# Final row sums with buffers of their own, loaded in three sets, and one flag that guards a full repeat

### Which function is being tuned?

```python
x = x + gnn(layernorm(x), adj)        # four masked score maps, sigmoid, alpha @ h, + bias
h = layernorm(x)
probs = softmax(h @ gate_w + gate_b)
top_probs, top_idx = top_k(probs, 2); top_probs /= sum(top_probs)
h1, h2 = h @ w1[e], h @ w2[e]                     # 16 experts, hidden 256
expert_out = (silu(h1) * h2) @ w3[e]
x = x + sum over the two chosen experts of expert_out * top_prob
```

### What was edited?

The sums are divided into three sets: groups 0 to 10, one every fourth tile from tile 184; groups 11 to 22, one every second tile from tile 240; groups 23 to 31, after the tile loop. The loads of the last set wait for 264 of the 271 tiles to be stored instead of all. There are ten load buffers (two new ones, the rest reused) and eight buffers for sums, so `xall` is only read. For each set VectorE computes whether its rows are complete (for the last set: that the list holds at most 264 tiles that are not empty). The branches are gone: where a set isn't complete, its loads read a spare block of rows instead (the row index is a loaded value), and after the last sum one flag decides whether all 32 groups are done again.

```diff
+NEAR, NEAR_COVER, NEAR_STEP = 11, 20, 4
+NEAR_FROM = TPG * (NEAR_COVER + 1) + RING
-EARLY = 20
-COVER = 27
-FIRST_SUM = TPG * (COVER + 1) + TPG
+EARLY, COVER, FIRST_SUM, SUM_STEP = 23, 27, 240, 2
+STORED = 264
...
+        LAST_ROWS = (4, 5, 6, 7, 8, 9, 0, 1, 2, 3)
+        def rows_of(i):
+            if i >= GROUPS:
+                return i % 4
+            if i >= EARLY:
+                return LAST_ROWS[i - EARLY]
+            return 4 + i % 2 if i < NEAR else (i - NEAR) % 4
+        def total_of(i):
+            return i % 2 if i < NEAR else (i - NEAR) % 8
+        def sum_at(q):
+            g, off = divmod(q - NEAR_FROM, NEAR_STEP)
+            if not off and 0 <= g < NEAR:
+                return g
+            g, off = divmod(q - FIRST_SUM, SUM_STEP)
+            if not off and 0 <= g < EARLY - NEAR:
+                return g + NEAR
+            return None
...
+            def load_y(i):
+                tier = (i >= NEAR) + (i >= EARLY)
+                if i in (0, NEAR, EARLY):
+                    sp.wait_ge(s_known[tier], KNOWN[tier])
+                if i == 0:
+                    sp.wait_ge(s_spare, 16)
+                used = uses(rows_of, i)
+                if used:
+                    sp.wait_ge(s_a2, used[-1] + 1)
+                r, g = rows_of(i), i % GROUPS
+                if i < GROUPS:
+                    g = sp.value_load(source[0:1, g:g + 1], min_val=0, max_val=SPARE)
                 sp.dma_start(yin[r]..., y_g[:, bass.ds(g, 1), :]...).then_inc(s_yin[r], 16)
...
             for r in range(YRING):
+                sp.wait_ge(s_y[r], 16 * (STORED // YRING))
+            for g in range(EARLY, GROUPS):
+                load_y(g)
+            for r in range(YRING):
                 last = max(t for t in range(TILES) if t % YRING == r)
                 sp.wait_ge(s_y[r], 16 * (last // YRING + 1))
-            with sp.If(held[0] == 0):
-                ...
-            with sp.Fori(EARLY // 4, GROUPS // 4) as t:
-                for r in range(4):
-                    sp.wait_ge(s_a2, t * 4 + (r - 3))
-                    load_y(t * 4 + r, r)
+            sp.wait_ge(s_complete, 1)
+            held = sp.value_load(complete[0:1, 0:1], min_val=0, max_val=1)
+            with sp.If(held == 0):
+                for i in range(GROUPS, 2 * GROUPS):
+                    load_y(i)
...
-                v.tensor_tensor(xv, xv, yin[r][:, :, 0, :], ALU.add).then_inc(s_a2, 1)
+                v.tensor_tensor(total[k], xv, yin[r][:, :, 0, :], ALU.add).then_inc(s_a2, 1)
...
+            def settle(n, last):
+                first, end = (0, NEAR, EARLY, GROUPS)[n:n + 2]
+                ...
+                    v.scalar_tensor_tensor(over[:, :], listed[:, :], -float(P), ends[:, (end - 1) * E:end * E],
+                                           ALU.mult, ALU.add).then_inc(known, 1)
+                    v.tensor_reduce(left[:, n:n + 1], over[:, :], X, ALU.max)
+                else:
+                    dve.wait_ge(s_li, GROUPS * LI)
+                    v.tensor_single_scalar(left[:, n:n + 1], tailf[:, :], -float(STORED), ALU.add)
+                ...
+                v.tensor_single_scalar(source[:, first:end], source_f[:, first:end], float(SPARE), ALU.add).then_inc(known, 1)
+                if n == 2:
+                    v.tensor_reduce(complete[:, :], full_rows[:, :], X, ALU.min).then_inc(s_complete, 1)
```

More of the change, by code:

```diff
@@ L19 @@
 XS_ROWS = DUMMY + E * P
-Y_ROWS = 2 * TOKENS + 2 * E * P
+Y_ROWS = 2 * TOKENS + 2 * E * P + 2 * GB * P
+SPARE = (2 * TOKENS + 2 * E * P) // (2 * GB * P)
 ROW = D + 2
@@ L127, in build @@
         over = sb("over", [1, E])
-        early = sb("early", [1, 1], I32)
-        earlyf = sb("earlyf", [1, 1])
+        listed = sb("listed", [1, E])
+        left = sb("left", [1, 3])
+        full_rows = sb("full_rows", [1, 3])
+        complete = sb("complete", [1, 1], I32)
+        source_f = sb("source_f", [1, GROUPS])
+        source = sb("source", [1, GROUPS], I32)
+        own_rows = [sb(f"own_rows{b}", [P, 2 * GB * D]) for b in range(2)]
+        own_sum = [sb(f"own_sum{b}", [P, GB * D]) for b in range(2)]
         tiles = sb("tiles", [1, 2, LIST], I32)
@@ L202, in build @@
         s_apart = sem("waits_taken_apart")
-        s_early = sem("early_sums_decided")
-        s_yin = [sem(f"y_loaded{r}") for r in range(4)]
+        s_known = [sem(f"rows_known{n}") for n in range(3)]
+        s_complete = sem("completeness_known")
+        s_spare = sem("spare_rows_stored")
+        s_yin = [sem(f"y_loaded{r}") for r in range(10)]
         s_a1 = sem("first_sum")
         s_a2 = sem("second_sum")
-        s_out = [sem(f"out_stored{r}") for r in range(4)]
+        s_out = [sem(f"out_stored{r}") for r in range(8)]
         block = ctx.enter_context(nc.Block())
@@ L313, in has, with uses @@
             return not isinstance(s, int) or 0 <= 2 * TPG * s + c < TILES
+        KNOWN = (7, 7, 4)
+        LAST_ROWS = (4, 5, 6, 7, 8, 9, 0, 1, 2, 3)
[7 more added lines that the diff above has]
+            return i % 2 if i < NEAR else (i - NEAR) % 8
+        def uses(of, i):
+            return [j for j in range(i) if of(j) == of(i)]
+        def sum_at(q):
[6 more added lines that the diff above has]
+            return None
         def tile(s, c):
@@ L330, in build @@
         scv = sc[:, :, :].rearrange("p k n -> p (k n)")
+        padr = padx[:, :, :].rearrange("p e r -> p (e r)")
         yin = [v_.rearrange("p (g c d) -> p g c d", g=GB, c=2)
-               for v_ in (scv[:, 0:1024], scv[:, 1024:2048], sel_lk[:, :], al_h2T[:, :])]
+               for v_ in (scv[:, 0:1024], scv[:, 1024:2048], sel_lk[:, :], al_h2T[:, :], own_rows[0][:, :], own_rows[1][:, :],
+                          hx[0][:, 0:1024], hx[1][:, 0:1024], padr[:, 0:1024], padr[:, 1024:2048])]
+        total = [v_.rearrange("p (g d) -> p g d", g=GB)
+                 for v_ in (own_sum[0][:, :], own_sum[1][:, :], hN[0][:, :], hN[1][:, :], hT[:, :], pen[:, 0:GB * D],
+                           adji[0][:, 0:GB * D].bitcast(F32), adji[1][:, 0:GB * D].bitcast(F32))]
         hxv = [h[:, :].rearrange("p (c g r) -> p c g r", c=2, r=ROW) for h in hx]
@@ L344, in load_adj @@
                              adj[:, bass.ds(u * GB, GB), :]).then_inc(s_adj[b], 16)
-            held = []
-            y_g = y[0:2 * TOKENS, :].rearrange("(u p r) d -> p u (r d)", p=P, r=2 * GB)
-            def load_y(g, r):
+            y_g = y[:, :].rearrange("(u p r) d -> p u (r d)", p=P, r=2 * GB)
+            def load_y(i):
[10 more added lines that the diff above has]
+                    g = sp.value_load(source[0:1, g:g + 1], min_val=0, max_val=SPARE)
                 sp.dma_start(yin[r].rearrange("p g c d -> p (g c d)"), y_g[:, bass.ds(g, 1), :].rearrange("p u r -> p (u r)")).then_inc(s_yin[r], 16)
@@ L359, in early_load @@
                     sp.wait_ge(s_lg, GROUPS)
[L360 to L371, removed]
+                    for r in range(YRING):
+                        sp.wait_ge(s_y[r], 16 * (TPG * (COVER + 1) // YRING))
+                g = sum_at(q)
+                if g is not None:
+                    load_y(g)
             load_x(0, 0)
@@ L410, in body @@
                         load_weights(u)
+                    if isinstance(s, int) and u == WPARTS:
+                        sp.dma_start(y_g[:, SPARE:SPARE + 1, :].rearrange("p u r -> p (u r)"), padr[:, 0:2 * GB * D]).then_inc(s_spare, 16)
                 if step == "F" and has(s, c):
@@ L436, in _ @@
             for r in range(YRING):
+                sp.wait_ge(s_y[r], 16 * (STORED // YRING))
+            for g in range(EARLY, GROUPS):
+                load_y(g)
+            for r in range(YRING):
                 last = max(t for t in range(TILES) if t % YRING == r)
                 sp.wait_ge(s_y[r], 16 * (last // YRING + 1))
-            with sp.If(held[0] == 0):
-                for r in range(4):
-                    load_y(r, r)
-                with sp.Fori(1, EARLY // 4) as t:
-                    for r in range(4):
-                        sp.wait_ge(s_a2, t * 4 + (r - 3))
-                        load_y(t * 4 + r, r)
-            with sp.Fori(EARLY // 4, GROUPS // 4) as t:
-                for r in range(4):
-                    sp.wait_ge(s_a2, t * 4 + (r - 3))
-                    load_y(t * 4 + r, r)
+            sp.wait_ge(s_complete, 1)
[3 more added lines that the diff above has]
+                    load_y(i)
         @block.gpsimd
@@ L677, in _, with store @@
         def _(act):
[L679 to L683, removed]
+            def store(i):
+                act.wait_ge(s_a2, i + 1)
+                g, r = i % GROUPS, total_of(i)
+                act.dma_start(out[:, bass.ds(g * GB, GB), :], total[r]).then_inc(s_out[r], 16)
             def early_store(q):
[L687 to L694, removed]
+                g = sum_at(q - 4)
+                if g is not None:
+                    store(g)
             def scaled(k):
@@ L784, in _ @@
             program(act, body)
```

(72 more changed lines are left out.)

### What did one profiled run look like?

How to read it: one execution, slowest core, us unless ns; L and a number is a source line. 1 busy time by engine, 2 the same in 40 slices (tenths; PEclk the granted TensorE clock), 3 DMA queues, 4 the chain that set the end, 5 groups by cost and what they waited for, 6 DMA issues and landing times.

```text
span 786.8 us, 23371 instructions
## 1 busy us (share of the span) xinstructions
PE 700.7 (89%) x4739; PEld 546.4 (69%) x4740; DVE 597.2 (76%) x2815; ACT 591.7 (75%) x1426; POOL 525.5 (67%) x555
## 2 busy tenths in 40 slices
PE   4777799999999999999999999999999987499920
PEld 3766677778777877777877777777777665366610
DVE  6798898888888888888888888888887652166636
ACT  4666788888888888888888888888888754277720
POOL 3045557777777777777777777777777777666630
PEclk9898999999999999999999999999999998799975
DMA  5842333333333333333333333333322222599959
GB/s 142 304 162 65 93 96 109 107 106 110 106 104 107 104 103 106 100 104 102 104 99 103 89 106 93 104 103 107 94 81 80 83 79 82 191 297 300 320 184 360
DMA packets 78751, 104.06 MB, mean 132 GB/s; under 512 B 15856, under 2 KB 52720, under 8 KB 78048
## 3 DMA queue, kind: packets, MB, share of 16 engines
q1 hardware_dynamic: 57072, 59.06, 26.4%
q0 software_dynamic: 17008, 35.90, 13.6%
q10 hardware_dynamic: 4608, 8.39, 2.8%
HBM read 57.97 MB, written 45.32 MB: 131 GB/s over the span
## 4 chain that ended last, share of the span: by engine, by line
PE 62%; POOL 10%; issue 9%; DMA 4%; DVE 2%; SPq 0%; POOLq 0%; ACT 0%; DVEq 0%
PE bH L658 22%; PE bO L669 12%; PE bE L552 10%; PE bXH L650 6%; POOL expert_rows L516 5%; POOL dispatched L502 4%; PE bXH L646 4%; PE bE L568 2%; PE bR L588 2%; DMA al_h2T<-expert_rows 1%; PE bT L540 1%; PE bE L580 1%; DMA xg<-dispatched 1%; DMA sel_lk<-expert_rows 1%; DMA expert_rows<-yo,xg 1%
## 5 line engine op out<-in xcount | busy, mean ns | idle before, releaser
L516 POOL DMA_INDIRECT expert_rows<-yo,xg x271 | 270.4, 998 | 100.4 <-issue 76.3
L502 POOL DMA_INDIRECT dispatched<-hx,slot x256 | 248.2, 969 | 129.7 <-issue 82.9
L658 PE MATMUL bH<-w,xh 128*128 x542 | 280.4, 599 | 0.3 <-issue 0.3
L669 PEld LDWEIGHTS bO<-w3s,xh 128*128 128x128 f32 x1084 | 162.6, 192 | 137.4 <-issue 136.5
L1100 DVE TENSOR_TENSOR hid<-sl,bH 128x256 f32<-128x256 f32 x271 | 112.0, 414 | 98.8 <-ACT sl L770 89.8
L669 PE MATMUL bO<-w3s,xh 128*128 x1084 | 167.6, 278 | 1.9 <-ACT yo L774 1.5
L770 ACT ACTIVATE sl<-bH 128x256 f32<-128x256 f32 x271 | 103.5, 382 | 65.6 <-PE bH L658 62.9
L766 ACT ACTIVATE xh<-bXH 128x384 f32<-128x384 f32 (+1 forms) x274 | 131.9, 481 | 25.8 <-PE bXH L650 18.4
L552 PE MATMUL bE<-sc,hT 128*128 128x128 f32 x1024 | 139.1, 283 | 8.4 <-ACT sc L697 4.0
L552 PEld LDWEIGHTS bE<-sc,hT 128*128 128x128 f32 x1024 | 128.4, 198 | 11.5 <-issue 6.0
L774 ACT ACTIVATE yo<-bO,xg 128x128 f32<-128x128 f32 x271 | 99.5, 367 | 30.2 <-DMA expert_rows<-yo,xg 8.3
(11 more groups left out here) (127 smaller groups left out, 855.2 us busy)
## 6 DMA issues: line engine op xcount, KB each, us to landing
xg<-dispatched SPq DMA_DIRECT2D x271, 65.0 KB
xall<-in_x SPq DMA_DIRECT2D x32, 256.0 KB
adji<-in_adj_t SPq DMA_DIRECT2D x32, 256.0 KB
sc<-expert_rows SPq DMA_DIRECT2D x16, 512.0 KB
out_x<-xall ACTq DMA_DIRECT2D x32, 256.0 KB, 5.0
expert_rows<-yo,xg POOLq DMA_INDIRECT x271
w<-in_w SPq DMA_DIRECT2D x4, 1024.0 KB, 7.1
dispatched<-hx,slot POOLq DMA_INDIRECT x256, 2.3
```

The source lines that it names most:

```text
L502: nc.gpsimd.indirect_dma_start(out=xs[:, :], out_offset=bass.IndirectOffsetOnAxis(ap=slot[b][:, n:n + 1], axis=0), in_=hx[b][:, n * ROW:(n ...
L516: nc.gpsimd.indirect_dma_start(out=y[:, :], out_offset=bass.IndirectOffsetOnAxis(ap=xg[o % RING][:, D:D + 1].bitcast(U32), axis=0), in_=yo ...
L658: nc.tensor.matmul(bH[h_ % 2][:, :], xh[h_ % 2][:, 0:P], w12[:, bass.ds(e * (2 * HID), 2 * HID)], start=True, stop=True).then_inc(s_hp, 1)
L669: last = nc.tensor.matmul(bO[:, 0:D], xh[(c - 1) % 2][:, (1 + h) * P:(2 + h) * P], w3s[:, bass.ds(e * (2 * D) + h * D, D)], start=(h == 0) ...
```

### What were the times without the change?

| | |
|---|---|
| median of 3 runs | 788.24 us (787.92 to 792.51) |
| the profiled execution | 788.62 us, span 786.8 us |
| PE busy | 700.7 us (89%) |
| DVE / ACT / POOL busy | 597.2 / 591.7 / 525.5 us |
| mean DMA rate over the span | 132 GB/s |
| chain that ended last | PE 62%, POOL 10%, issue 9%, DMA 4%, DVE 2% |

### What was predicted before the run?

Tiles, one at a time, bound the kernel until about 756 us, then DMA bounds the last sums; 788.2 - 7 - 10 - 3 + 2 + 1 = 771 us, range 763 to 782.

### Did it help?

Faster: a run takes 1.1% less time than it did.

| | before | after |
|---|---|---|
| median | 790.01 us (787.92 to 792.51, 4 runs) | 783.18 us (775.55 to 784.44, 4 runs) |
| ratio after / before | | 0.9894, 95% interval 0.985 to 0.9937 |
| the profiled execution | 788.62 us, span 786.8 us | 784.07 us, span 782.3 us |
| PE / DVE / POOL busy | 700.7 / 597.2 / 525.5 us | 706.7 / 599.7 / 528.1 us |

The changed kernel is about 1.1% faster: the medians lie 6.8 us apart and the ratio is worth 8.4, of the 17 us forecast. The median is 1.2 us outside the range of 763 to 782 us. All sets were complete: the last row load is issued at 767.10 us of the trace, and after the last sum nothing was repeated.

A forecast was written before the change was run, and what follows sets the result against it.

The forecast's parts named there:

- Nine groups instead of twelve summed at the end: After the tile loop: DMA-bound loads at 2.34 us per group, nine groups take 21.1 us instead of 28.1, 7.0 less.
- The last loads start seven tiles earlier: Last loads wait for 264 tiles, not 271: seven at 1.74 us, 12.2 us, less 2 for shared DMA: 10 less.
- The wait ahead of tile 233 goes: At tile 233: the group 0 load no longer holds up its tile load, the wait moves to tile 240: 3 us less.
- The first set costs 2 us among tiles 184 to 228: Tiles 184 to 228: eleven sums of 1.4 us fall among busy VectorE and TensorE, most hides: 2 us more.
- The flags, the last store and the closing branch: The flags, the last store without overlap and the closing branch together add 1 us.
- The rival: After the last sum: one set incomplete, all 32 groups done again, 75 us more, end near 846 us; slower by over 1% 0.14.

### Why was the prediction wrong?

The prediction was 771 us, range 763 to 782, with 17 us of gain; the changed kernel takes 783.18 us against 790.01 before (ratio 0.9894, interval 0.985 to 0.9937). Run again beside another series of the kernel before, it took 780.94 against 791.23 us. So the range was missed narrowly, but the gain was 7 to 10 us instead of 17. The direction and the mechanism of the gain held. The size didn't, for two reasons: a cost was left out, a register read on the engine that issues the loads, and the saving of nine groups instead of twelve was sized by an average that doesn't hold.

**The main cause of the small gain.** The change replaced a branch by a row index that SyncE reads from SBUF before every row load. Ahead of the change, SyncE needed 2.74 us for one row load and two tile loads; with the read it needed 3.45 us (3.34 to 3.65 in the other traces with the read, 2.88 and 2.76 in those with constants). TensorE does two tiles in 3.27 us. Just ahead of its first row load there SyncE had also stood still for 2.9 us, waiting for VectorE to write the flag and the indices of the second set, which shortened its lead. So between tiles 240 and 262 SyncE, until then faster than TensorE, became the slower of the two, the rest of its lead ran out, and TensorE waited three times, 3.3 us in all, for tile loads. With the row indices made constants and all else left as changed, the kernel took 774.27 us against 780.94 us for the changed kernel beside it, and TensorE's waits were gone, although SyncE again stood still for 3.3 us ahead of the second set. Of the 8.3 us between these two traces (781.3 and 773.0 us), 3.6 us were there before tile 8 and are chance, which leaves 4.7 us for the reads; the medians say 6.7. The reverse agrees: the same reads put into the 20 early loads of the kernel before made it 9.2 us slower (800.44 against 791.23 us), with 3.51 us for one row load and two tile loads. The prediction counted the flags at 1 us in a lump with two other things and never asked what SyncE spends on each load.

**The main cause of the gain.** Loading the last groups after 264 tiles instead of 271. With only that wait put back to all tiles the kernel took 792.02 us, ratio 1.001 (0.9964 to 1.0056) to the kernel before. The overlap is worth 9 to 11 us, as much as the whole net gain; what nine groups instead of twelve save is used up by the first set, the reads and a longer end.

The terms of the sum, one by one:

- *Nine groups instead of twelve summed at the end, 7.0 us less.* The stretch from the first late load to the end shrank from 28.1 to 24.7 us, by 3.4. The step that failed divided 28.1 us by twelve and took nine such parts. That stretch isn't uniform: in the kernel before, the DMA moved 258 GB/s in its first 3 us, 301 in the next four, about 410 from 768 to 782 us and 94 in its last 3. The views by stretch of before and then after show a slow head, a full middle and an almost empty end in both:

```profile
758.68:762.00 3.32, 0.00 (x0) 0.00 (x0) 0.19 (x1) 0.00 (x0) 0.00 (x0) 0.50 0.72 258
...
770.00:774.00 4.00, 0.00 (x0) 0.00 (x0) 3.05 (x5) 0.00 (x0) 0.00 (x0) 0.50 1.03 409
...
784.00:786.80 2.80, 0.00 (x0) 0.00 (x0) 0.05 (x1) 0.00 (x0) 0.00 (x0) 0.50 0.25 94
```

```profile
757.60:760.00 2.40, 2.26 (x15) 1.54 (x13) 0.77 (x2) 1.73 (x5) 1.64 (x2) 1.00 0.68 186
...
768.00:772.00 4.00, 0.00 (x0) 0.00 (x0) 2.78 (x5) 0.00 (x0) 0.00 (x0) 0.50 1.04 414
...
779.00:782.30 3.30, 0.00 (x0) 0.00 (x0) 0.00 (x0) 0.00 (x0) 0.00 (x0) 0.50 0.22 82
```

  Taking groups out shortens the middle alone, where one group's 786 KB take 1.92 us at 410 GB/s, so three groups are 5.8 us by this estimate. Measured with nothing else on the DMA, from the first late load to the start of the last sum, it was 5.3 us: 24.7 us for twelve groups before, 19.4 for nine in the kernel whose last set waits for all tiles. The rest of the distance to 3.4 us belongs to two other terms, sharing and the end. Over the six traces with nine late groups the whole stretch took 24.3 to 25.9 us (24.7 to 25.9 with the reads, 24.6 and 24.3 with constants), so a single trace fixes this term to about 1 us.

- *The last loads start seven tiles earlier, 12.2 us less 2 us for sharing the DMA with the remaining scatters.* The scatters of tiles 263 and 270 lie 10.7 us apart in the kernel before, so seven tiles were priced 1.5 us too high: the step of 1.74 us averaged over 41 tiles, the slow ones right behind the gap at tile 232 included. But sharing cost only 0.6 to 0.9 us (20.1 and 20.4 us up to the last sum instead of 19.4), so two errors cancel and the net 10 us were about right. That part is luck.

- *The wait ahead of tile 233 goes, 3 us less.* The mechanism was right: tile 233 follows 3.2 us behind tile 232 instead of 4.7. That is 1.5 us; 3 us took a normal step of 1.7 us, but the first tile after the gap runs at a lower granted clock in both kernels and takes 3.2 us after the change (granted clock 0.56 before and 0.50 after, from tile 232 to tile 233). The scatters of tiles 224 to 240 lie 1.2 us closer than before.

- *The first set costs 2 us among tiles 184 to 228.* Measured 2.5 us in the trace, and 2.2 us between the traces of two kernels that differ in that set alone, both with constant indices. Right.

- *The flags, the last store and the closing branch, 1 us.* This step failed too, and cost the most: it put the register reads at nothing. They show as 3.3 us lost between tiles 232 and 263 against the kernel before, though the other savings should have shortened that stretch by 2.0 us (51.1 us before, 49.1 with constants). That is 5.3 us in the profiled run, and 3.4 and 3.7 us in two further traces of the same program up to there (52.6 and 52.8 us). What was counted came out somewhat larger too: from the start of the last sum to the end it is 3.4 us before and 4.6 to 5.4 in the traces of the changed kernels, 1.2 to 2.0 us more. Which of the last store, the flag and the branch takes that wasn't tested.

- *The start.* 4.6 us of the distance between the two profiled runs arose before tile 8, where the granted clock from 90 to 100 us was 0.52 instead of 1.00. The kernel that differs from the changed one only behind the last tile ran that stretch at 1.00 and was 4.9 us earlier at tile 8. So the changed program doesn't force it, and it may be part of why the runs of one kernel spread over 3 to 9 us here. Whether it comes as often in both kernels wasn't counted, nor was its cause found.

- *The rival, a set that isn't complete and a full repeat at 846 us,* didn't happen.

### What carries over to other kernels?

Count the issuing engine's instructions for each transfer, register reads included, and set that beside the period of the engine that it feeds: here 2.74 us against 3.27 was harmless and 3.45 was not. Replacing a branch by a loaded index isn't free when the index is read in the same queue that prefetches. Reading the indices early, or keeping the branch outside, may avoid that; neither was tried here. When a stretch bound by DMA is shortened, price the part taken out by the rate of its full middle (5.8 us here, 5.3 measured), not by the average of the stretch (7.0), and expect its head and its last store to stay.

### What did the runs show of the hardware?

- One value that SyncE reads from SBUF into a register, with the address made from it, costs it about 0.6 to 0.8 us: for a row load with two tile loads 3.45 us against 2.88 without the read in the changed kernel, and 3.51 against 2.74 us in the kernel before. Nine row loads in a row took 9.5 us to issue with the read and 5.6 us without; the last of the nine waited for a sum in both.
- A 65 KB load issued 1.1 us behind a 512 KB load of the same engine landed 4.86 us after issue; one with no such load ahead was in use 2.0 us after issue.
- The same instructions gave a granted clock of 1.00 or 0.52 from 90 to 100 us, in a part of the kernel with many short waits of TensorE, and tile 8 came 4.9 us apart, a difference that was still there at tile 176 (554.08 against 559.29 us).
